# Products of the normalised input made beside the edge sort, and a shorter last graph stage

**Trace summary.** One profiled execution on the slowest core, in us unless ns is written; L12 is line 12 of the kernel. 1 busy time (PEld: TensorE's weight loads), 2 busy tenths in 40 slices (PEclk: granted clock), 3 DMA queues, 4 the chain that ended last, 5 costly groups with the idle time before them and its releaser, 6 DMA issues. The chain is left out here.

```text
span 2149.6 us, 31188 instructions
## 1 busy us (share of the span) xinstructions
PE 1743.0 (81%) x10492; PEld 1241.8 (58%) x10492; DVE 957.3 (45%) x2175; ACT 487.6 (23%) x1118; POOL 352.7 (16%) x441
## 2 busy tenths in 40 slices
PE   3459999949887674999939999999999715799991
PEld 3458999949887463666624445555444315566660
DVE  8988999956663253444461001110100256233334
ACT  2118888821110210222202000000000101222220
POOL 0103333300000002233110000000000000455550
PEclk7569999969999775999969999999999855899996
DMA  3104444420002540233167543444655061122216
GB/s 86 46 17 131 138 137 139 138 49 1 2 20 84 89 158 20 87 110 111 29 151 189 150 123 101 110 116 126 181 149 149 19 190 50 39 58 58 58 52 179
DMA packets 125024, 206.39 MB, mean 96 GB/s; under 512 B 34382, under 2 KB 102507, under 8 KB 124536
## 3 DMA queue, kind: packets, MB, share of 16 engines
q1 hardware_dynamic: 94608, 175.50, 30.0%
q0 software_dynamic: 25056, 23.92, 4.2%
q10 hardware_dynamic: 5250, 5.54, 0.9%
HBM read 140.65 MB, written 66.59 MB: 96 GB/s over the span
## 5 line engine op out<-in xcount | busy, mean ns | idle before, releaser
L2008 PE MATMUL bank_w<-strips_w,room_w 125*128 125x500 f32 (+1 forms) x700 | 269.2, 546 | 18.5 <-POOL strips_w L1893 16.6
L2008 PE MATMUL bank_w<-strips_w,later_w 125*128 125x500 f32 (+1 forms) x700 | 264.1, 538 | 3.2 <-DVE aggT_w L2071 1.6
L2008 PEld LDWEIGHTS bank_w<-strips_w,room_w 125*128 125x128 f32 x700 | 128.4, 193 | 161.5 <-issue 161.0
L2008 PEld LDWEIGHTS bank_w<-strips_w,later_w 125*128 125x128 f32 x700 | 126.0, 190 | 141.6 <-issue 139.7
L730 DVE TENSOR_TENSOR hot_b<-hot_b,marks 125x1512 bf16<-125x1512 bf16 (+1 forms) x175 | 150.9, 862 | 23.1 <-DVE hot_b L723 0.2
L823 PE MATMUL p_cw<-hot_b 125*125 125x252 bf16 x625 | 151.9, 278 | 9.3 <-ACT h L778 2.9
L826 PE MATMUL p_cw<-hot_b 125*125 125x126 bf16 x1250 | 150.9, 220 | 0.0
L826 PEld LDWEIGHTS p_cw<-hot_b 125*125 125x125 bf16 x1250 | 145.6, 138 | 0.0
L759 POOL COPY degs_now<-marks 125x16 bf16 (+3 forms) x175 | 90.2, 516 | 275.4 <-PE p_cw L826 195.9
L1027 PE MATMUL p_agg<-xparts,counts 125*125 125x192 bf16 x1250 | 110.9, 251 | 14.2 <-PEq L63 14.2
L1027 PEld LDWEIGHTS p_agg<-xparts,counts 125*125 125x125 bf16 x1250 | 109.2, 140 | 14.6 <-issue 14.6
(11 more groups left out here) (417 smaller groups left out, 2720.0 us busy)
## 6 DMA issues: line engine op xcount, KB each, us to landing
strips_w<-weights_dram SPq DMA_DIRECT2D x50, 875.0 KB
strips_w<-weights_dram SPq DMA_DIRECT2D x50, 492.2 KB
weights_dram<-h SPq DMA_DIRECT2D x100, 218.8 KB
w_first<-in_L_ffn_w_dram SPq DMA_DIRECT2D x16, 1024.0 KB
weights_dram<-h SPq DMA_DIRECT2D x75, 164.1 KB
w_all<-in_L_ffn_W_dram SPq DMA_DIRECT2D x16, 512.0 KB
y_u<-results_dram SPq DMA_DIRECT2D x10, 560.0 KB
strips_w<-weights_dram SPq DMA_DIRECT2D x50, 101.6 KB
```

The lines of the kernel that those rows point to most:

```text
L2008: mm = nc.tensor.matmul(bank[2 * c + f][:, 0:k * P], rows[:, s, f * 128:(f + 1) * 128], strips[:, n % RING, lo:lo + k * P], start=(s == 0) ...
```

**Timings so far.**

- median of 3 runs: 2149.2 us (2143.49 to 2157.46)
- profiled execution: 2151.36 us, span 2149.6 us
- PE busy, share of span: 1743.0 us, 81%
- DVE busy: 957.3 us, 45%
- ACT busy: 487.6 us, 23%
- moved through memory: read 140.65 MB, written 66.59 MB

**Task.**

```python
N, D, E = 3125, 256, 50000           # nodes, features, edges; P = 64 channels are convolved
def _L0_gnn_ref(x, ...):             # called with the layer-normalised input
    x_conv, x_skip = x[:, :64], x[:, 64:]
    x_static = x_conv
    for i in range(3):               # symmetric normalisation by degree, self-loops
        x_static = relu(_gcn_conv(x_static, src, dst, W_static[i], b_static[i]))
    ew = gelu(x @ W1 + b1) @ W2 + b2
    x_dyn_agg = segment_sum(x_conv[dst] * ew[src], src)
    x_full = concatenate([x_static + x_dyn_agg, x_skip], axis=-1)
    return x_full @ W_aggr + b_aggr
x = x + _L0_gnn_ref(_layernorm(x), ...)
x = x + _L0_ffn_ref(_layernorm(x), ...)      # untouched by the change, as are the next two
x = x + _L1_gnn_ref(_layernorm(x), ...)
x = x + _L1_ffn_ref(_layernorm(x), ...)
```

**Modification.** In `sort_edges` the statistics of the input and its inverse root are made before the rounds instead of in them. TensorE, between groups of five matmuls of the rounds from the second on, transposes the normalised rows two tiles at a time, makes the hidden layer, and per tile three products: the skip channels with `W_aggr` (together with the first convolution's product), and the gate. All use the eighth PSUM bank, and ScalarE takes every result out of it. The products are stored (`g.skip`, 3.2 MB, in five pieces; `g.both`, 1.6 MB, in one), the normalised rows no longer are. `static_degrees` is merged into `static_messages`, which only scales a loaded product and splits it, ScalarE making the parts. GpSimd multiplies the gate into `g.dyn` in the first `static_sums`; the third adds `g.dyn`. `first_gnn_out` keeps one matmul per tile over 64 channels, and adds the loaded skip product, the bias and x, in five pieces loaded by two queues.

```diff
 sort_edges, SyncE
-                for m in range(T // 5):
-                    now = slice(m * 5, (m + 1) * 5)
-                    sp.wait_ge(normal, (m + 1) * 5)
-                    move(sp, g.xn.rearrange("(t p) d -> p t d", p=P)[:, now, :], x[:, now, :], xn_out)
-                sp.wait_ge(xn_out, T // 5 * 32)
+                sp.dma_start(w1[:], g.L0_gnn_W1.rearrange("(f i) o -> i f o", i=128)).then_inc(nn_in, 16)
...
+                for m in range(T // CHUNK):
+                    sp.wait_ge(nn_out_read, (m + 1) * CHUNK)
+                    r = m % 2 * CHUNK
+                    move(sp, g.skip[:, m * CHUNK:(m + 1) * CHUNK, :], skip[:, r:r + CHUNK, :], skip_out[m % 2])
+                move(sp, g.both, both, both_out)
+                for k in range(2):
+                    sp.wait_ge(skip_out[k], (T // CHUNK + 1 - k) // 2 * 32)
+                sp.wait_ge(both_out, 32)
 sort_edges, ScalarE
+                act.wait_ge(nn_in, 96)
+                for q, (t0, k) in enumerate(TWOS):
+                    act.wait_ge(nn_turned, q + 1)
+                    A.copy(xT[:, q % 2, 0:k].rearrange("i u f e -> i (u f e)"),
+                           bank[7][:, 0:k * F * P]).then_inc(nn_turn_read, 1)
...
+                    act.wait_ge(nn_hid, q + 1)
+                    A.activation(hid[:, q % 2, 0:k].rearrange("i u e -> i (u e)"), bank[7][:, D:D + k * P], ACT.Gelu,
+                                 bias=b1[:, 0:1]).then_inc(nn_gelu, 1)
+                    for t in range(t0, t0 + k):
+                        act.wait_ge(nn_out, t + 1)
+                        if t >= 2 * CHUNK:
+                            act.wait_ge(skip_out[t // CHUNK % 2], t // (2 * CHUNK) * 32)
+                        A.copy(skip[:, t % (2 * CHUNK), :], bank[7][0:P, 0:D])
+                        A.copy(both[:, :, t, :], bank[7][0:P, D:D + 2 * C0].rearrange("p (a c) -> p a c", a=2)
+                               ).then_inc(nn_out_read, 1)
 sort_edges, TensorE
+                def turn_two(q):
+                    t0, k = TWOS[q]
+                    pe.wait_ge(normal, t0 + k)
+                    if q > 0:
+                        pe.wait_ge(nn_out_read, t0)
+                    for u in range(k):
+                        for c in range(F):
+                            mm = nc.tensor.transpose(bank[7][:, (u * F + c) * P:(u * F + c + 1) * P],
+                                                     x[:, t0 + u, c * 128:(c + 1) * 128], g.ident[0:P, 0:P])
+                    mm.then_inc(nn_turned, 1)
...
+                def out_one(q, u):
+                    t0, k = TWOS[q]
+                    pe.wait_ge(nn_gelu, q + 1)
+                    pe.wait_ge(nn_out_read, t0 + u)
+                    nc.tensor.matmul(bank[7][0:P, 0:BOTH], xT[:, q % 2, u, 0, :], low[:], start=True, stop=False,
+                                     skip_group_check=True)
+                    nc.tensor.matmul(bank[7][0:P, 0:D], xT[:, q % 2, u, 1, :], high[:], start=False, stop=True,
+                                     skip_group_check=True)
+                    nc.tensor.matmul(bank[7][0:P, BOTH:BOTH + C0], hid[:, q % 2, u, :], w2[:], start=True,
+                                     stop=True, skip_group_check=True).then_inc(nn_out, 1)
...
+                STRETCH = 5
+                slots, pieces = (J - 1) * T // STRETCH, 2 * len(TWOS) + T
+                pe.wait_ge(nn_in, 96)
+                begun = 0
                 for j in range(J):
                     pe.wait_ge(pair_ready, 2 * j + 2)
                     for d in range(T):
+                        while j > 0 and d % STRETCH == 0 and begun * slots < pieces * ((j - 1) * (T // STRETCH) + d // STRETCH + 1):
+                            beside(begun)
+                            begun += 1
 static_messages
+                move(sp, scaled, g.both[:, 0], product_in)
...
+                def start(m):
+                    whole, own, dinv = scaled[:, at(m), :], g.own[:, at(m), :], g.dinv_s[:, at(m), None].to_broadcast(shape)
+                    V.tensor_tensor(whole, whole, dinv, ALU.mult).then_inc(scaled_ready, 1)
+                    dve.wait_ge(scaled_ready, m + 1)
+                    V.tensor_tensor(own, whole, dinv, ALU.mult).then_inc(own_done, 1)
+
+                def subtract(m, k):
+                    dve.wait_ge(part_ready, order.index((m, k - 1)) + 1)
+                    dve.wait_ge(own_done, m + 1)
+                    V.tensor_tensor(scaled[:, at(m), :], scaled[:, at(m), :], g.parts[0][:, at(m), k - 1, :],
+                                    ALU.subtract).then_inc(left_ready, 1)
 first_gnn_out
+                for m in range(T // CHUNK):
+                    move(sp, skip[:, at(m), :], g.skip[:, at(m), :], skip_in[m])
...
+                turn_tiles(nc, pe, g.h, C0, psum[0:2], g.ident, turn_read, turned)
...
+                        mm = nc.tensor.matmul(psum[2 + n % 6][0:P, u * D:(u + 1) * D], hT[:, (t0 + u) * P:(t0 + u + 1) * P],
+                                              wa[:], start=True, stop=True)
...
+                act.dma_start(ba[:], g.L0_gnn_b_aggr[None, :].to_broadcast([P, D])).then_inc(ba_in, 16)
+                for m in range(T // CHUNK):
+                    move(act, x[:, at(m), :], g.x.rearrange("(t p) d -> p t d", p=P)[:, at(m), :], x_in[m])
...
+                    dve.wait_ge(skip_in[m], 32)
+                    V.tensor_tensor(skip[:, at(m), :], skip[:, at(m), :], ba[:, None, :].to_broadcast([P, CHUNK, D]),
+                                    ALU.add).then_inc(skipped, 1)
+                    dve.wait_ge(x_in[m], 32)
+                    dve.wait_ge(skipped, m + 1)
+                    V.tensor_tensor(x[:, at(m), :], x[:, at(m), :], skip[:, at(m), :], ALU.add).then_inc(based, 1)
```

More of the change, by code:

```diff
@@ L121, in sort_edges @@
         rest = sb("left0", [P, T, C0], F32)
-        dst_in, src_in, w_in, x_in, xn_out = sem("dst_in"), sem("src_in"), sem("w_in_a"), sem("x_in_a"), sem("xn_out")
+        HID, BOTH, CHUNK = 128, D + C0, 5
+        xT, hid = sb("xT_a", [128, 2, 2, F, P], F32), sb("hid_a", [HID, 2, 2, P], F32)
+        w1, b1, w2 = sb("w1_a", [128, F, HID], F32), sb("b1_a", [HID, 1], F32), sb("w2_a", [HID, C0], F32)
+        low, high = sb("low_a", [128, BOTH], F32), sb("high_a", [128, D], F32)
+        skip, both = sb("skip_a", [P, 2 * CHUNK, D], F32), sb("both_a", [P, 2, T, C0], F32)
+        dst_in, src_in, w_in, x_in = sem("dst_in"), sem("src_in"), sem("w_in_a"), sem("x_in_a")
         consts, ones_set, ones_marked = sem("consts_a"), sem("ones_set"), sem("ones_marked")
@@ L132, in sort_edges @@
         rows_done, var_ready, rstd_ready, scale_ready = (sem(k) for k in ("rows_done0", "var_ready0", "rstd_ready0", "scale_ready0"))
+        cleared, nn_in = sem("cleared_a"), sem("nn_in")
+        nn_turned, nn_turn_read, nn_hid, nn_gelu = (sem(k) for k in ("nn_turned", "nn_turn_read", "nn_hid", "nn_gelu"))
+        nn_out, nn_out_read, both_out = (sem(k) for k in ("nn_out", "nn_out_read", "both_out"))
+        skip_out = [sem(f"skip_out{k}") for k in range(2)]
         normal, part_ready, rest_ready = sem("normal"), sem("part_ready0"), sem("rest_ready0")
+        TWOS = [(t, min(2, T - t)) for t in range(0, T, 2)]
         by_row = lambda a: a.rearrange("(q n) -> q n", q=Q)
@@ L153, in _ @@
                 move(sp, x, g.x.rearrange("(t p) d -> p t d", p=P), x_in)
-                for m in range(T // 5):
-                    now = slice(m * 5, (m + 1) * 5)
-                    sp.wait_ge(normal, (m + 1) * 5)
-                    move(sp, g.xn.rearrange("(t p) d -> p t d", p=P)[:, now, :], x[:, now, :], xn_out)
-                sp.wait_ge(xn_out, T // 5 * 32)
+                sp.dma_start(w1[:], g.L0_gnn_W1.rearrange("(f i) o -> i f o", i=128)).then_inc(nn_in, 16)
+                sp.dma_start(b1[:], g.L0_gnn_b1[:, None]).then_inc(nn_in, 16)
+                sp.dma_start(w2[:], g.L0_gnn_W2).then_inc(nn_in, 16)
+                sp.dma_start(high[:], g.L0_gnn_W_aggr[128:D, :]).then_inc(nn_in, 16)
+                sp.wait_ge(cleared, 1)
+                sp.dma_start(low[C0:128, 0:D], g.L0_gnn_W_aggr[C0:128, :]).then_inc(nn_in, 16)
+                sp.dma_start(low[0:C0, D:BOTH], g.L0_gnn_W_static[0]).then_inc(nn_in, 16)
+                for m in range(T // CHUNK):
[6 more added lines that the diff above has]
+                sp.wait_ge(both_out, 32)
             @block.gpsimd
@@ L166, in _ @@
                            allow_small_or_imprecise_dtypes=True).then_inc(consts, 1)
+                G.memset(low[:], 0.0).then_inc(cleared, 1)
                 G.memset(ones16[:], 1.0).then_inc(ones_set, 1)
@@ L201, in _ @@
                 A.copy(g.xparts[:, :, 0, :], x[:, :, 0:C0]).then_inc(part_ready, 1)
-                for k in range(1, 3):
-                    act.wait_ge(rest_ready, k)
-                    A.copy(g.xparts[:, :, k, :], rest[:]).then_inc(part_ready, 1)
+                act.wait_ge(nn_in, 96)
[3 more added lines that the diff above has]
```

(166 more changed lines are left out.)

72 lines of the change are left out of this document (15 added, 57 removed).

**Outcome.** The edit saved 1.6% of the run time.

The changed kernel takes 2114.32 us (median of 4 runs, 2112.6 to 2117.72) against 2149.5 us before in the same comparison: a ratio of 0.9844, 95% interval 0.9817 to 0.9871. The profiled execution took 2112.6 us, its span is 2110.9 us.

A forecast was written before the change was run, and what follows sets the result against it. Stages run one after another with barriers, so their gains and losses add; VectorE bounds the sort's loop. Terms of -39 - 14 + 5 + 2 + 7 = -39 us gave 2110 us, range 2094 to 2126.

The forecast's parts named there:

- Last stage: Last graph stage, from about 687 to 774 us before: forecast to end near 735, a gain of 39 us.
- after that only the last chunk's two additions and a few evictions are left: Last graph stage, work after its data lands: forecast at about 7 us, not 47.
- the landing: Last graph stage: reads of the same size remain, so the data was forecast to land again near 727 us.
- First messages: From the load to the first aggregation, 36 us: one barrier, transposes and product go; start near 468, a gain of 14 us.
- Edge sort: Sort stage, VectorE bounding its loop: forecast to lose 5 us, 2 us and 7 us.
- loop growth: Edge sort's loop: ScalarE sits in the chain of every piece, so 5 us were charged.
- an inverse root ahead of the loop: Edge sort: the inverse root now stands before the loop and waits for ScalarE, costing 2 us.
- the last stores: End of the edge sort: the last 0.64 MB of products and 1.6 MB of small ones leave late, costing 7 us.
- the moved work just fits into TensorE's idle time, at a faster clock: Edge sort: moved work, most of 54.6 us, just fits TensorE's 54 us free; its clock should rise from 0.55.

**Why the prediction was right.**

The forecast was 2110 us, with 2094 to 2126 as its range; the kernel took 2114.3 against 2149.5 us before. The main cause of the gain is the shorter last graph stage: 86.7 us before, 52.0 after. With that stage alone put back, the kernel took 2141.84 us, 0.9991 (0.9973 to 1.0008) of the time before, so the rest of the change nets to nothing that can be measured.

- **Last stage, forecast to gain 39 us; it gained 34.7.** The total was nearly right by luck: two errors of opposite sign almost cancelled. The forecast had the 6.4 MB of x and of the stored product land 40 us after the stage's start, as the same number of bytes did before, and the stage end some 8 us behind that: 48 us. The data landed some 29 us after the start (near 714 us, at 229 GB/s), and the stage ended 23 us behind it: ScalarE issued transfers until 709.7 before it copied the transposed rows that TensorE multiplies, so VectorE could not add TensorE's results before 715.5, and then still had 20 us of additions to do. The step that failed is "after that only the last chunk's two additions and a few evictions are left"; its error of 15 us stands against one of 11 us the other way in the landing. With SyncE issuing those transfers and nothing else changed, the stage ended 7 us behind the data, as the forecast had it; the stage then took 35.4 us and the kernel 2093.4.
- **First messages, forecast to gain 14 us; they gained 14.3** (36.3 to 22.0 us, 22.0 to 23.0 in every variant). What stays there, the load, the additions and casts and the barrier, was forecast at 21.4 us. No variant took this part back alone; it is read from the traces.
- **Edge sort, forecast to lose 14 us; it lost 12.5.** With the products beside the rounds left out, the next stage began at 149.7 us, not 161.7, and the kernel took 2101.8 us: the products and their late stores are the cost. The loss was forecast as 5 us of loop growth, 2 for an inverse root ahead of the loop and 7 for the last stores. For the first two together, VectorE's last instruction of the rounds ended 6.3 us later. That is one wait of 7.95 us for TensorE, less 3.0 us that VectorE lost before to the first of two GpSimd subtractions, which now falls into this wait; some 1.2 us more were there before the wait (the third round began at 50.10, not 48.87 us). The wait for the root itself did not occur: its reciprocals are issued after the first round's operands, by when ScalarE's root is long done (35.3 against 41.4 us). Whether the reordered statistics cost the 1.2 us is not shown; they also began 1.1 us later. The last stores cost 6.3 us: VectorE's wait for TensorE before it reads the banks out grew from 1.8 to 4.1 us, and the barrier's wait for stores from 1.5 to 5.5 us.
- **That the moved work just fits into TensorE's idle time, at a faster clock, was right.** TensorE did 67.6 us of work in 77 at a granted clock of 1.00, where it had been 0.55. A group of the moved pieces (two tiles) takes 7.2 us, as much as the rounds give it. So a late start is never made up: when the pieces began with the fourth round, the one long wait became eight short ones (8.8 us in all) and the next stage began at 165.0. When ScalarE normalised only eight tiles ahead, the waits in the rounds shrank to 1.8 us, but the next stage began just 1.9 us earlier, at 159.8, because two VectorE instructions that GpSimd's subtractions stretch then followed each other closely and one group of pieces took 14.3 us.
- **Not forecast:** the edge-count stage was 2.9 us shorter (297.2 to 294.4). In every variant it lasted 294 to 296 us, also without the products, so TensorE's clock in the sort is not the reason. In the one trace before, TensorE waited 2.9 us for buffers whose stores were late, which the trace after does not show; whether that belongs to the kernel before or to that execution stays open.

**What to carry to other kernels.**

ScalarE did nothing else while it issued transfers: before transfers go to a second queue, see what the engine that issues them owes the others at that moment (24 us of issuing here cost 16.6 us of the stage). Work that exactly fills another loop's idle time makes up no delay, whether at its start or later, so the free time to look for is that of the whole chain of a piece, including the engine that empties its bank. And where a stage's end is forecast by a landing time, work out the consumer's own time from its first to its last instruction as well: here it was 20 us of additions against 29 us of landing.

**What the runs showed of the hardware.**

Loads of x (1 KB rows) and of the product (5 KB per partition and piece) together moved 229 GB/s, against 166 to 175 GB/s for loads of 1 KB rows in the same stage before. The second queue is not the reason, as one queue gave 230; the length of the rows was not tested by itself.

While GpSimd subtracts the bf16 part from the rest of the rows (75.6 to 79.2 us), VectorE's `place_a` takes 4.59 us, against 1.80 otherwise:

```profile
75.64 3.59 POOL L202 TENSOR_TENSOR left<-left,xparts 125x1600 f32<-125x1600 f32 x1 [15.25 <-ACT xparts L232]
```

The same was seen in each variant where the two met. The Trainium skill, "SBUF — State Buffer", section "Who interferes with whom", says that a VectorE instruction with two SBUF inputs contends with a GpSimd instruction that reads SBUF, and that the second to issue is blocked rather than slowed; the trace agrees, as the excess (2.8 us) is about what was left of GpSimd's instruction when `place_a` began (2.9 us).

After TensorE had stood idle for 4.7 us, two 320-column f32 matmuls took 1.43 us at a granted clock of 0.50 (131 to 134 us), the lower of its two levels, against 0.80 before the pause at 1.00. From 140 us on two such matmuls took 0.81 us again.
